# Finished results turned by transposes, expert weights scaled at the start, and two waits at the end of linear attention moved

## The edit

`finish` on PE turned a block's result with four products against `ident2` (two identities of 64 one above the other), which added the two halves of the bank while turning it. It now makes four transposes against the identity of 128, each of which leaves 128 columns, the two halves side by side. `finish` on DVE makes two additions where it made one: the first half to the residual, into `xc`, and after a drain the second half to that. The bank has 512 columns in use in place of 256, and `ident2` and its making are gone.

`scale_experts`, which scales the expert and router weights on ACT once their load has landed, stood at the end of the first block of linear attention. It now stands before the first block's squares.

At the end of linear attention ACT copies the last block's output (`outputs(NBLK - 1)`) before the first part of the split of the last but one block's queries and keys (`high(NBLK - 2)`), not after it. On PE the wait for `on_ok` of the last block (DVE has added the output that PE turned) stands behind the first score product instead of before it.

```diff
-        ident2 = sb("ident2", [P, C])
...
             scale_attention()
+            scale_experts()
             embed_squares(0)
             root_embed(0)
             turned(0)
...
                 if n + 1 < NBLK:
                     turned(n + 1)
-                if n == 0:
-                    scale_experts()
             load_table(ACT.Exp)
             row(0, 5)
+            outputs(NBLK - 1)
             high(NBLK - 2)
-            outputs(NBLK - 1)
             middle(NBLK - 2)
...
-            v.tensor_tensor(ident2[:, :], ident[:, 0:C], ident[:, C:P], ALU.add)
...
             def finish(n):
                 dve.wait_ge(en_ps, at(n))
+                en = bank[7].rearrange("p (t s c) -> p t s c", t=TPB, s=2)
                 dve.wait_ge(xh_ok, at(n))
+                v.tensor_tensor(xc[:, :, :], h_all[:, tiles(n), :], en[:, :, 0, :], ALU.add)
+                dve.drain()
+
                 wait(dve, out_done, at(n, 0, 16))
-                v.tensor_tensor(fin[:, :, :], h_all[:, tiles(n), :], bank[7][:, 0:TPB * C].rearrange("p (t c) -> p t c", t=TPB), ALU.add).then_inc(fin_ok, 1)
+                v.tensor_tensor(fin[:, :, :], xc[:, :, :], en[:, :, 1, :], ALU.add).then_inc(fin_ok, 1)
                 dve.drain()
...
             pe.wait_ge(rope_ok, at(NBLK - 2, 2, 2))
-            pe.wait_ge(on_ok, at(NBLK - 1))
             pe.wait_ge(v_ok, at(NBLK - 2))
             for g in range(len(STEPS)):
                 stand = parts_of(g)
                 score(g, 0)
+                if g == 0:
+                    pe.wait_ge(on_ok, at(NBLK - 1))
                 max_units(stand[0], stand[1])
...
                 take(7)
                 for t in range(TPB):
-                    last = mm(bank[7][:, t * C:(t + 1) * C], yT[:, t * P:(t + 1) * P], ident2[:, :], start=True, stop=True)
+                    last = nc.tensor.transpose(bank[7][:, t * P:(t + 1) * P], yT[:, t * P:(t + 1) * P], ident[:, :])
                 last.then_inc(en_ps, 1)
```

## The program it belongs to

```python
def _L0_tok_ref(x, shared_embedding, hash_weights_table):
    hw = hash_weights_table[x]
    hashes = (a * x[..., None] + b) % P % M + IC
    ...
    return jnp.einsum('bsh,bshe->bse', hw, shared_embedding[hashes])

def _L0_attn_ref(r_prime, Q, E):
    Omega = jnp.einsum('bti,hij,buj->bhtu', r_prime, Q, r_prime) * mask   # causal
    return jnp.einsum('bhtu,hij,buj->bti', Omega, E, r_prime)

def _L0_ffn_ref(x, ln1_w, ln2_w, wq, wk, wv, wo, router_w, w1, w2, w3):
    h = _rmsnorm(x, ln1_w)
    ...                                    # q, k, v with rotary angles, causal softmax
    x = x + y @ wo.T
    flat = _rmsnorm(x, ln2_w).reshape(-1, Cx)
    probs = jax.nn.softmax(flat @ router_w.T, axis=-1)
    ...                                    # the best two, their weights made to sum to 1
    for e in range(NE):
        hh = _silu(flat @ w1[e].T) * (flat @ w3[e].T)
        out = out + weights[:, e:e + 1] * (hh @ w2[e].T)
    return x + out.reshape(Bx, Tx, Cx)

h = _L0_tok_ref(x, shared_embedding, hash_weights_table)
h = h + _L0_attn_ref(_layernorm(h), Q, E)
h = h + _L0_ffn_ref(_layernorm(h), ln1_w, ...)
```

## The kernel as it stood

| | |
|---|---|
| time, median of 3 runs (lowest, highest) | 555.96 us (555.66, 556.01) |
| the profiled execution's time, and its span in the trace | 557.6 us, 555.8 us |
| busy: PE, DVE, ACT, POOL | 90%, 70%, 58%, 45% of the span |
| mean granted clock of TensorE | 0.993 of full speed |
| chain that ended last: PE, DVE, issue, POOL | 56%, 18%, 10%, 6% |
| DMA, mean over the span | 29 GB/s |

### Its profile

The page is one execution under the profiler, slowest core; times in us unless marked ns, Lnnn a source line. Parts: engine busy times, 40 slices in busy tenths (PEclk is TensorE's granted clock), DMA queues, the critical chain, the costliest instruction groups (busy, mean ns, idle before and its releaser), DMA issues.

```text
span 555.8 us, 10844 instructions
## 1 busy us (share of the span) xinstructions
PE 502.4 (90%) x3608; PEld 224.0 (40%) x3608; DVE 389.9 (70%) x853; ACT 324.8 (58%) x755; POOL 252.0 (45%) x277
## 2 busy tenths in 40 slices
PE   0079899999988999999999989999999999999997
PEld 0055455555543343434343344333243443334333
DVE  6645688888879999898989988852306465665543
ACT  1136466665643576667667768778983555334441
POOL 6777777773011302043020110020209888777884
PEclk9999799999999999999999999999999999999999
DMA  2511123343224000002000000000000000000000
GB/s 57 125 20 19 46 52 98 89 111 103 59 66 121 11 2 2 1 2 66 1 3 0 1 3 2 1 1 1 1 2 0 11 0 12 9 11 9 1 9 20
DMA packets 18430, 15.98 MB, mean 29 GB/s; under 512 B 9800, under 2 KB 14664, under 8 KB 18376
## 3 DMA queue, kind: packets, MB, share of 16 engines
q1 hardware_dynamic: 14896, 13.05, 8.2%
q0 software_dynamic: 3072, 2.14, 2.4%
q10 hardware_dynamic: 408, 0.10, 0.1%
HBM read 11.77 MB, written 3.41 MB: 27 GB/s over the span
## 4 chain that ended last, share of the span: by engine, by line
PE 56%; DVE 18%; issue 10%; POOL 6%; DVEq 3%; DMA 2%; ACT 2%; SPq 2%; POOLq 0%; ACTq 0%
PE ps L1594 13%; PE ps L1475 8%; PE ps L1376 7%; PE ps L1460 7%; PE ps L1612 6%; DVE mxc L1022 5%; POOL emb L518 4%; DVE pexp L947 2%; PE ps L1273 2%; DVE ps L1026 2%; PE ps L1623 2%; POOL embw L513 1%; PE ps L1331 1%; PE ps L1322 1%; DMA qk_parts<-qkp 1%
## 5 line engine op out<-in xcount | busy, mean ns | idle before, releaser
L798 ACT ACTIVATE pexp<-ps 128x512 f32<-128x512 f32 (+3 forms) x320 | 153.7, 538 | 60.3 <-PE ps L1463 35.0
L1022 DVE TENSOR_REDUCE mxc<-ps 128x1 f32<-128x512 f32 (+3 forms) x225 | 140.9, 678 | 17.8 <-PE ps L1376 14.0
L1376 PE MATMUL ps<-Ks,Qs 96*128 96x512 bf16 (+3 forms) x320 | 101.6, 349 | 7.5 <-DVE mxc L1022 3.9
L1234 DVE TENSOR_TENSOR emb<-pexp,ps 128x512 f32<-128x512 f32 x88 | 60.3, 688 | 65.0 <-ACT pexp L814 63.8
L1460 PE MATMUL ps<-Qs,Ks 99*128 99x512 bf16 (+3 forms) x320 | 104.8, 349 | 1.0 <-issue 0.6
L814 ACT ACTIVATE pexp<-ps 128x512 f32<-128x512 f32 x88 | 52.5, 597 | 62.9 <-PE ps L1594 60.3
L1594 PE MATMUL ps<-products,w 64*128 64x512 f32 x352 | 83.3, 608 | 1.9 <-DVE emb L1234 1.9
L1475 PE MATMUL ps<-pexp,Vn 128*32 128x512 f32 (+3 forms) x640 | 75.0, 541 | 1.5 <-ACT hT L750 0.9
L518 POOL DMA_INDIRECT emb<-table,rows x64 | 64.6, 1010 | 20.0 <-issue 19.2
L1376 PEld LDWEIGHTS ps<-Ks,Qs 96*128 96x128 bf16 x320 | 29.7, 97 | 78.1 <-issue 58.0
L540 POOL TENSOR_SCALAR var<-var 128x4 f32<-128x4 f32 x8 | 1.6, 204 | 119.0 <-ACT squares L761 96.7
(11 more groups left out here) (214 smaller groups left out, 704.9 us busy)
## 6 DMA issues: line engine op xcount, KB each, us to landing
Qs<-qk_parts SPq DMA_DIRECT2D x48, 64.0 KB
qk_parts<-qkp SPq DMA_DIRECT2D x8, 288.0 KB
csb<-cos SPq DMA_DIRECT2D x8, 192.0 KB
csb<-sin SPq DMA_DIRECT2D x8, 192.0 KB
Ks<-qk_parts SPq DMA_DIRECT2D x48, 32.0 KB
emb<-table,rows POOLq DMA_INDIRECT x64
out<-fin SPq DMA_DIRECT2D x8, 128.0 KB, 2.0
w<-w SPq DMA_DIRECT2D x2, 352.0 KB, 4.5
```

The lines of the kernel that those rows point to most:

```text
L798: a.activation(pexp[:, g % 2, h, off:], score_bank(g, h)[:, off:], ACT.Exp, scale=float(HD) ** -0.5).then_inc(exp_ok, 1)
L1022: v.tensor_reduce(mxc[:, h:h + together, t, c], unit_bank(u)[:, 0:together * w].rearrange("p (h s) -> p h s", s=w), AX, ALU.max).then_inc( ...
L1234: v.tensor_tensor(hu[:, q % HU, :], sg[:, q % 2, :], bank[2 * (q % GATES) + 1], ALU.mult).then_inc(hu_ok, 1)
L1376: last_mm = mm(dst, Qs[0:KSC, BLOCKS[j], h + i, t * P:(t + 1) * P], Ks[0:KSC, batch_blocks(j) + c, (h + i) // 2, 0:w], start=True, stop=no ...
```

## Measured

The kernel now needs 0.83% less time.

The changed kernel takes 551.82 us (median of 8 runs, 550.37 to 553.65) where the kernel before takes 555.99 us (8 runs, 555.51 to 558.83). The ratio is 0.9917, with a 95% interval from 0.9899 to 0.9935: faster by 0.8%, some 4 us (3.6 to 5.6 us by the interval). The profiled execution has a span of 549.4 us and a granted clock of 0.995; the one of before had 555.8 us and 0.993.

A forecast was written before the change was run, and what follows sets the result against it. The prediction took PE to bound the kernel in the expert stage. Seven finishes at 0.6 us gave 4.2 us and all other terms nothing, so 555.96 - 4.2 = 551.8 us, with a range of 550.3 to 553.9 us.

The forecast's parts named there:

- the largest term: Expert stage, `finish` on PE: seven of the eight finishes give back 0.6 us each, 4.2 us in all.
- PE bounds the expert stage, so PE's time in `finish` counts in full.: Expert stage: the chain of waits is one PE group after another, and `finish` holds PE in it for 1.03 us.
- Each finish inside the stage gives back 0.6 us: 1.03 less 0.44.: Expert stage: transposes at `norm`'s 0.44 us replace products of 1.03 us, about 0.6 us in each of seven finishes.
- The second addition is hidden inside the stage and costs 0.5 us at the end, where the transposes give as much back.: DVE's `finish`: hidden in the stage by 2.94 us of idle time; at the end 0.5 us each way, net nothing.
- Scaling the expert weights early brings nothing.: First block of linear attention: ACT is freed sooner but waited for PE anyway, and the chain runs through gathers; nothing.
- The moved waits bring nothing, for the loads of queries and keys hold PE later, and these follow SP's own queue.: End of linear attention: first score product maybe 1 us sooner, loads landing until 182.0 us; counted nothing, up to 1.3 us upside.

## Afterwards

### Why the prediction was right

The prediction was 551.8 us, and 551.82 was measured. That it agrees so closely is luck, for the largest term was too big by 1.1 us. Its main cause holds: the transposes in `finish` shorten PE's work in the expert stage. With that part alone the kernel took 552.58 us against 556.29, ratio 0.9915 (0.9883 to 0.9947), and the stretch from the first expert gate product to the end fell from 142.34 to 139.19 us. With the other parts and without it, it stayed at 142.25 to 142.27. That is 3.1 of the 4.2 us. The steps, one by one:

**"PE bounds the expert stage, so PE's time in `finish` counts in full."** Right. With the turning products made twice over, 0.89 or 0.90 us more in each of eight finishes and 7.2 us in all, the stretch grew by 7.07 us.

**"Each finish inside the stage gives back 0.6 us: 1.03 less 0.44."** This term was mis-sized, though its mechanism was right: the transposes hold PE for 0.59 us, and 0.44 us per finish is given back, 3.1 us in seven and not 4.2. The 0.44 us had been read from four transposes of the same shape in softmax attention, where bf16 products stand on either side of them. In the expert stage, between float32 products, the trace of before already had the price. This is its timeline (start us, us, engine, line, operation), first in softmax attention, then in the expert stage:

```profile
236.49 0.60 PE L1483 MATMUL ps<-ident,hT 128*128 128x128 f32 x4
236.92 0.38 PE L1460 MATMUL ps<-Qs,Ks 99*128 99x512 bf16 x1
...
416.23 0.65 PE L1483 MATMUL ps<-ident,hT 128*128 128x128 f32 x4
416.82 0.70 PE L1594 MATMUL ps<-products,w 64*128 64x512 f32 x2
```

From the start of the first transpose to the start of what follows it is 0.43 us in the one place and 0.59 in the other. Single transposes start 0.11 us apart in both; what differs is the step into them and the step out, 0.17 and 0.20 us. One transpose's own duration, 272 ns, is neither of the two prices, for its neighbours run under it. The Trainium skill's page "TensorE: Matmul & The Clock Gate", section "Part 4: PE-mode transpose", gives about 275 ns for a 128x128 transpose in one kernel's context, beside a figure for bf16 data; the trace agrees with a median duration of 272 ns, for float32 data.

**"The second addition is hidden inside the stage and costs 0.5 us at the end, where the transposes give as much back."** Right. With one addition left out of the changed kernel, the stretch shrank by 0.50 us, all behind the last transposes. PE's start of the last finish to the end of DVE's work takes 1.61 us; it took 1.56.

**"Scaling the expert weights early brings nothing."** Right as far as the times tell: alone it gave a ratio of 0.9998 (0.9977 to 1.0019), 1.3 us less to 1.1 more.

**"The moved waits bring nothing, for the loads of queries and keys hold PE later, and these follow SP's own queue."** Not refuted, and not shown to be right in full. No change in time was measured: the two moved waits alone gave a ratio of 1.0001 (0.9976 to 1.0027), which leaves room for 1.3 us less or 1.5 more. The waits did what they were moved for. In the kernel before, ACT copied the last output only after it had waited 2.12 us for the store of block 5's split queries and keys to DRAM to land, after which SP's queue loads them back, and DVE added the output 5.41 us behind that store; with the copy put first it comes at 4.47. But the chain of waits still runs through the loads. First the kernel before, then the changed one, both at full clock there (start us, us, what):

```profile
161.05 3.83 DMA qk_parts<-qkp
...
180.05 1.95 DMA Ks<-qk_parts
182.00 0.31 PE ps L1376
```

```profile
159.23 3.06 DMA qk_parts<-qkp
...
177.54 1.50 DMA Ks<-qk_parts
179.04 0.31 PE ps L1377
```

Counted from that store, the last piece of keys landed after 20.95 us in the kernel before, after 20.69 in the one with the turning products made twice, and after 19.81 in the changed kernel. From its landing to the first gate product of the experts it took 231.46, 231.43 and 231.10 us. So the whole way from the store to the gate product, 252.41, 252.12 and 250.91 us, is 1.2 to 1.5 us shorter in the changed kernel, and 0.9 to 1.1 us of that is a sooner landing; 0.3 to 0.4 us is left. The store itself had landed sooner, after 3.06 us for 3.83. No run shows that the moved waits have to do with that: with both moved it took 3.35 and 3.55 us in two other traces, and 3.46 to 3.87 in the five with ACT's order as before. DVE was nearly as tight: just before it met the chain it was idle for 0.17 us. So how much of the sooner landing would have reached the gate product without the sooner addition is open.

Where TensorE ran at 1.2 GHz for 6.8 us in that stretch, it took 252.95 and 252.87 us with both waits moved, and 252.85, 252.87 and 253.34 us with ACT's order as before: between nothing and 0.5 us gained. In the kernel with the waits alone DVE had to wait 1.62 us there for the slower PE.

So the sum came out right although `finish` inside the stage had been counted 1.1 us too high. Of the measured 4.2 us, 3.1 belong to `finish`, as the stretch from first gate product to the end shows. Whether the other 1.1 us belong to the moved waits, to sooner landings or to executions that happened to have less time at the low clock stays open: the eight times of either kernel spread over 3.3 us, more than the rest that is to be shared out.

### What to carry to other kernels

Read the price of an instruction group where it will stand, among the same neighbours, from its first start to the start of what follows: the same four transposes held PE for 0.43 us between bf16 products and for 0.59 us between float32 ones. When an in-order engine has two pieces of work, the one whose input is ready can go ahead of one that waits for a DMA: here DVE then got its data 4.47 to 4.49 us after a store however soon that landed, where it had been 5.03 to 5.45. But such a gain need not reach the end: here the loads behind it still stood on the chain, and for the moved waits alone no gain in time was measured. A stretch that got shorter in one trace is to be cut once more, at the transfer on its chain, before the change gets the credit. A change of this size is compared by stretches of the trace that the clock and the transfers leave alone.

### What the hardware showed that was not expected

TensorE's granted clock fell to 0.50, that is 1.2 GHz, for 3.4 to 10.2 us in the first 100 us of all eight traces, and in five of them again for 6.8 us somewhere between 166 and 184 us, with the same code there or nearly so. These are stretches of the kernel before, with PE waiting for DVE in the first of them (columns as in the stretch table above):

```profile
53.00:57.00 4.00, 2.64 (x28) 1.52 (x26) 2.79 (x5) 2.08 (x11) 3.09 (x4) 0.95 0.11 19
57.00:60.00 3.00, 2.50 (x18) 1.20 (x20) 1.92 (x5) 0.77 (x3) 2.39 (x3) 0.50 0.12 22
60.00:63.00 3.00, 3.00 (x14) 1.30 (x10) 1.39 (x3) 1.07 (x2) 2.19 (x3) 0.50 0.09 12
63.00:66.00 3.00, 3.00 (x32) 2.12 (x32) 2.11 (x8) 0.85 (x3) 2.29 (x3) 0.93 0.48 142
```

And two pieces of work in it, the second at full clock, from the chain of waits of the kernel before:

```profile
57.50 1.99 PE ps L1322 x16
...
141.54 1.09 PE ps L1322 x16
```

PE had stood idle for 1.78 us before the first, and the sixteen products that take 1.09 us took 1.99. The changed kernel's trace had an idle time of 3.23 us at the same kind of place, and the clock fell there for 3.4 us. But an idle time of 2.16 us in the kernel before, up to 41.34 us, was followed by no fall. In the later stretch PE of the kernel before was busy for 10.15 of the 13 us from 166 to 179 us. The fall began at about 167 and 168 us with the scaling alone and with the later wait alone, 1 to 2 us after PE had waited 1.3 and 1.4 us for the output that ACT copies; the kernel before had the same wait of 1.4 us and no fall. In the other three it began at about 172 to 176 us, with no wait of more than 0.4 us, for DVE or for loads, in the 4 us before it.

The Trainium skill's page "TensorE: Matmul & The Clock Gate", section "Why this matters for your kernels", says that idle gaps between bursts of matmuls bring the clock back down. The traces agree in part: the first fall came near the end of an idle time of PE of 1.8 to 3.2 us in all eight, but most of these are shorter than the gaps that the page warns of, and one of 2.16 us brought no fall. For the later fall the same page's section "A second HAM failure mode: psum-queue depth-cycling" tells of short idle times between groups that make the clock go down and up; three of the five traces fit it, but no run here tests it.
